# A four-layer convolution and attention chain: PSUM banks by tables per pair, and an irregular order on every engine

## What was changed

Each step of each pair gets a bank of its own from a table with one entry per pair, drawn from all eight banks, and waits are put where a bank's former reader may not be done. The loops over steps are replaced by written-out lists on all four computing engines. TensorE has 16 spare products instead of 37 (6 and 7 around the first layer and 24 in the loop become 6, 1, 1, 3, 1 and 4). The last pair's batch norm statistics are read straight from two banks. The constant products of layer 3 are put ahead of the batch norm. vals1_out and probs3_T_0 go from ScalarE to VectorE, vals3_0 from VectorE to ScalarE, h3_0 from ScalarE to VectorE, h3_1 and probs3_1 from VectorE to GpSimd. The input loads are not touched. The diff is cut to its core; the lists of TensorE are shown at their beginning and end.

```diff
--- before.py
+++ after.py
-        stats0 = sb("stats0", 128, NP, 6)
+        stats0 = sb("stats0", 128, NP + 1, 6)
...
-        K0, GRAM0, CTX_O0, MIX0, Y0, CTX0 = bank[0:2], bank[2], bank[3], bank[4], bank[5], bank[7]
-        PROJ1, VALS1, SCORE1 = bank[0], bank[1], bank[2]
-        ATT1 = [VALS1, SCORE1]
-        SCORE2 = bank[3:5]
-        SCORE3, NORM3 = bank[5:7], bank[7]
-        VALUES3 = [NORM3, SCORE3[1]]
-        ATT3 = [SCORE3[0], NORM3]
-
-        scores1_of_bank = SCORE1[:, 0:PI * CH * NP1].rearrange("p (k m) -> p k m", m=NP1)
+
+        def banks_by_pair(*numbers):
+            return [bank[n] for n in numbers]
+
+        KEYS0 = [banks_by_pair(0, 2, 4, 6, 1, 4, 7, 0), banks_by_pair(1, 3, 5, 0, 2, 3, 6, 6)]
+        GRAM0 = banks_by_pair(7, 7, 5, 5, 5, 3, 1, 3)
+        CTX0 = banks_by_pair(3, 7, 6, 2, 7, 7, 6, 2)
+        CTX_O0 = banks_by_pair(5, 0, 2, 1, 5, 0, 7, 4)
+        MIX0 = banks_by_pair(6, 1, 0, 4, 4, 1, 0, 3)
+        Y0 = banks_by_pair(0, 3, 2, 2, 5, 6, 5, 2)
+
+        PROJECT1 = banks_by_pair(6, 3, 5, 0, 4, 3, 1, 6)
+        VALUES1 = banks_by_pair(1, 6, 2, 7, 3, 5, 0, 2)
+        SCORES1 = banks_by_pair(7, 2, 7, 0, 4, 1, 2, 5)
+        TRANSPOSED1 = banks_by_pair(5, 7, 4, 5, 6, 2, 6, 1)
+        ATTENDED1 = [banks_by_pair(5, 7, 7, 7, 3, 0, 6, 4), banks_by_pair(0, 2, 5, 1, 6, 1, 7, 5)]
+        PROJECT2 = banks_by_pair(5, 2, 7, 7, 3, 4, 7, 3)
+        VALUES2 = banks_by_pair(0, 3, 1, 6, 4, 1, 0, 6)
+        SCORES2 = [banks_by_pair(0, 0, 2, 3, 2, 3, 3, 3), banks_by_pair(2, 3, 4, 2, 7, 2, 5, 7)]
+        TRANSPOSED2 = [banks_by_pair(4, 3, 2, 5, 6, 3, 2, 6), banks_by_pair(4, 3, 5, 0, 3, 6, 5, 6)]
+        ATTENDED2 = [banks_by_pair(6, 3, 2, 6, 6, 7, 4, 0), banks_by_pair(7, 1, 6, 5, 0, 6, 5, 3)]
+        MEAN3 = banks_by_pair(6, 6, 7, 1, 6, 0, 2, 4)
+        VAR3 = banks_by_pair(1, 4, 6, 4, 2, 5, 0, 2)
+        PROJECT3 = banks_by_pair(4, 4, 0, 2, 7, 1, 7, 5)
+        VALUES3 = [banks_by_pair(6, 5, 2, 7, 1, 1, 6, 1), banks_by_pair(7, 7, 4, 3, 6, 0, 5, 2)]
+        SCORES3 = [banks_by_pair(5, 0, 5, 1, 2, 3, 1, 3), banks_by_pair(2, 6, 0, 0, 0, 4, 0, 7)]
+        TRANSPOSED3 = [banks_by_pair(4, 0, 0, 1, 2, 1, 6, 5), banks_by_pair(4, 5, 1, 1, 7, 3, 4, 2)]
+        ATTENDED3 = [banks_by_pair(1, 1, 2, 4, 5, 7, 0, 1), banks_by_pair(7, 3, 7, 4, 2, 4, 6, 3)]
+
...
+        weights_bank, biases_bank, bias1_bank = bank[7], bank[1], bank[0]
+        last_y0 = [Y0[NP - 1][:, 0:N], bank[4][:, 0:N]]
...
             def keys0_0_of(p):
                 pe.wait_ge(x_in[p][0], 16)
-                if p >= 1:
-                    pe.wait_ge(shift0_0_ready, p)
+                if p == 5:
+                    pe.wait_ge(shift0_0_ready, 3)
                 for j in range(CH):
-                    mm = pe.matmul(K0[0][:, j * C:(j + 1) * C], x_all[:, p * PN + 0 * N + j * 128:p * PN + 0 * N + (j + 1) * 128],
+                    mm = pe.matmul(KEYS0[0][p][:, j * C:(j + 1) * C], x_all[:, p * PN + 0 * N + j * 128:p * PN + 0 * N + (j + 1) * 128],
                                    mat("k0_T"), start=True, stop=True)
                 mm.then_inc(keys0_0_done, 1)
 
             def keys0_1_of(p):
                 if p == 0:
                     pe.wait_ge(x_in[p][1], 16)
-                if p >= 1:
-                    pe.wait_ge(shift0_1_ready, p)
+                if p == 4:
+                    pe.wait_ge(shift0_0_ready, 2)
                 for j in range(CH):
-                    mm = pe.matmul(K0[1][:, j * C:(j + 1) * C], x_all[:, p * PN + 1 * N + j * 128:p * PN + 1 * N + (j + 1) * 128],
+                    mm = pe.matmul(KEYS0[1][p][:, j * C:(j + 1) * C], x_all[:, p * PN + 1 * N + j * 128:p * PN + 1 * N + (j + 1) * 128],
                                    mat("k0_T"), start=True, stop=True)
                 mm.then_inc(keys0_1_done, 1)
...
             def residual0_of(p):
-                if p >= 1:
-                    pe.wait_ge(y0_out_ready, p)
                 pe.wait_ge(mix0_res_ready, p + 1)
+                if p == 0:
+                    pe.wait_ge(context_o0_out_ready, 2)
                 for e in range(PI):
-                    mm = pe.matmul(Y0[:, e * N:(e + 1) * N], mix0[p % 2][:, e, :], x_all[:, p * PN + e * N:p * PN + (e + 1) * N],
+                    to = last_y0[e] if p == NP - 1 else Y0[p][:, e * N:(e + 1) * N]
+                    mm = pe.matmul(to, mix0[p % 2][:, e, :], x_all[:, p * PN + e * N:p * PN + (e + 1) * N],
                                    start=True, stop=True)
-                mm.then_inc(residual0_done, 1)
+                    if e == PI - 1 or p == NP - 1:
+                        mm.then_inc(residual0_done, 1)
 
             pe.wait_ge(zeros_ready, 1)
             keep_clock(6, spare=bank[7])
             pe.wait_ge(mats_in[0], 16)
-            for s in range(NP + 5):
-                if s < NP:
-                    keys0_0_of(s)
-                if 3 <= s < NP + 3:
-                    context0_of(s - 3)
-                if s >= 5:
-                    residual0_of(s - 5)
-                if 2 <= s < NP + 2:
-                    gram0_0_of(s - 2)
-                if s < NP:
-                    keys0_1_of(s)
-                if 2 <= s < NP + 2:
-                    gram0_1_of(s - 2)
-                if 4 <= s < NP + 4:
-                    mix0_of(s - 4)
-                if 3 <= s < NP + 3:
-                    context_o0_of(s - 3)
+            keys0_0_of(0)
+            keys0_1_of(0)
+            keys0_0_of(1)
+            keys0_1_of(1)
+            keep_clock(1, spare=bank[7])
+            keys0_0_of(2)
+            keys0_1_of(2)
+            keep_clock(1, spare=bank[7])
+            keys0_0_of(3)
+            gram0_0_of(0)
+            keys0_1_of(3)
+            gram0_1_of(0)
+            keys0_0_of(4)
...
-            pe.matmul(bank[6][:, 0:C], mat("q2", CQ), mat("centre2", CQ), start=True, stop=True)
-            pe.matmul(bank[6][:, C:2 * C], mat("q3"), mat("k3"), start=True, stop=True).then_inc(weights23_done, 1)
-            pe.matmul(bank[7][:, 0:C], mat("v3"), mat("o3_T"), start=True, stop=True)
-            pe.matmul(bank[4][:, 0:1], mat("o3_T"), vec("bv3"), start=True, stop=True).then_inc(vo3_done, 1)
-            keep_clock(7, spare=bank[2])
+            pe.matmul(weights_bank[:, 0:C], mat("q2", CQ), mat("centre2", CQ), start=True, stop=True)
+            pe.matmul(weights_bank[:, C:2 * C], mat("q3"), mat("k3"), start=True, stop=True)
+            pe.matmul(weights_bank[:, 2 * C:3 * C], mat("v3"), mat("o3_T"), start=True, stop=True).then_inc(weights23_done, 1)
+            pe.matmul(biases_bank[:, 0:1], mat("o3_T"), vec("bv3"), start=True, stop=True)
+            pe.matmul(biases_bank[:, 1:2], mat("k3"), vec("bq3"), start=True, stop=True)
+            pe.matmul(biases_bank[:, 2:3], mat("q3"), vec("bk3"), start=True, stop=True)
+            pe.wait_ge(bq3_cols_ready, 1)
+            pe.matmul(biases_bank[:, 3:4], bq3_cols[:, :], vec("bk3"), start=True, stop=True).then_inc(biases3_done, 1)
+            keep_clock(3, spare=bias1_bank)
...
             def project1_of(p):
                 if p == 0:
                     pe.wait_ge(proj1_ready, 1)
-                if p >= 1:
-                    pe.wait_ge(f1_1_ready, p)
-                if p >= 1:
-                    pe.wait_ge(pooled1_ready, p)
-                pe.matmul(PROJ1[:, :], proj1_s[:, :], y0[:, p * PN:(p + 1) * PN], start=True, stop=True).then_inc(project1_done, 1)
+                if p >= 6:
+                    pe.wait_ge(vals1_out_ready, p + 1 - 6)
+                pe.matmul(PROJECT1[p][:, :], proj1_s[:, :], y0[:, p * PN:(p + 1) * PN], start=True, stop=True).then_inc(project1_done, 1)
 
...
             def attend1_of(p):
-                pe.wait_ge(probs1_T_ready, p + 1)
+                if p == 0:
+                    pe.wait_ge(f1_1_ready, 4)
+                if p == 1:
+                    pe.wait_ge(probs1_T_ready, 2)
+                if p in (1, 2):
+                    pe.wait_ge(vals1_out_ready, p + 2)
+                if p == 2:
+                    pe.wait_ge(probs1_T_ready, 4)
+                if p == 3:
+                    pe.wait_ge(vals2_out_ready, 3)
+                if p == 3:
+                    pe.wait_ge(x3_1_ready, 1)
+                if p == 4:
+                    pe.wait_ge(gmean3_ready, 1)
+                if p == 5:
+                    pe.wait_ge(gvar3_ready, 1)
+                if p == 6:
+                    pe.wait_ge(exp2_1_ready, 5)
+                if p == 7:
+                    pe.wait_ge(gvar3_ready, 4)
+                if p == 7:
+                    pe.wait_ge(exp3_0_ready, 3)
                 for e in range(PI):
                     rows = slice(e * NP1, (e + 1) * NP1)
-                    mm = pe.matmul(ATT1[e][:, 0:N], vals1[p % 2][rows, :], probs1_T[p % 2][rows, :], start=True, stop=True)
+                    mm = pe.matmul(ATTENDED1[e][p][:, 0:N], vals1[p % 2][rows, :], probs1_T[p % 2][rows, :], start=True, stop=True)
                 mm.then_inc(attend1_done, 1)
```

(377 more changed lines are left out.)

1198 lines of the change are left out of this document (926 added, 272 removed).

## The computation

```python
# L0: linear attention, residual, batch norm over (batch, pixels)
q, k, v = proj(Wq), proj(Wk), proj(Wv)           # (16, 8 heads, 16, 256)
k = softmax(k, axis=-2)
context = einsum('bhdn,bhen->bhde', k, v)
out = einsum('bhdn,bhde->bhen', q, context)
y = einsum('oc,bchw->bohw', Wo, out) + x
x = (y - mean(y)) * rsqrt(var(y) + EPS) * gamma + beta   # mean, var over (0, 2, 3)

# L1: attention against max-pooled keys and values
f = conv1x1(x, Wf, bf)                            # 16 channels, 256 pixels
g = maxpool2x2(conv1x1(x, Wg, bg))                # 16 channels, 64 pixels
v = maxpool2x2(conv1x1(x, Wh, bh))                # 64 channels, 64 pixels
x = gamma * conv1x1(v @ softmax(f.T @ g).T, Wv, bv) + x

# L2: full attention, 16 channels in q and k
qc = (q - mean(q, axis=-1)) / Cq
x = gamma * (v @ softmax(qc @ k / sqrt(Cq)).T) + x

# L3: group norm (32 groups), full attention with 128 channels
h = group_norm(x, scale, bias)
o = softmax(q.T @ k * C ** -0.5) @ v              # q, k, v from h
x = x + Wo @ o + bo
```

## Where the time went without the edit

| | before |
|---|---|
| measured time, median of 2 runs | 189.09 us (188.95 to 189.22) |
| the profiled execution's own time | 190.01 us |
| its span | 188.2 us |
| TensorE (PE) busy | 171.2 us (91%) |
| VectorE (DVE) busy | 146.9 us (78%) |
| ScalarE (ACT) busy | 111.5 us (59%) |
| GpSimd (POOL) busy | 40.2 us (21%) |
| mean granted TensorE clock | 0.981 |

### Its profile

How to read it: one execution, slowest core, us unless ns; L and a number is a source line. 1 busy time by engine, 2 the same in 40 slices (tenths; PEclk the granted TensorE clock), 3 DMA queues, 4 the chain that set the end, 5 groups by cost and what they waited for, 6 DMA issues and landing times.

```text
span 188.2 us, 2840 instructions
## 1 busy us (share of the span) xinstructions
PE 171.2 (91%) x920; PEld 129.1 (69%) x923; DVE 146.9 (78%) x467; ACT 111.5 (59%) x309; POOL 40.2 (21%) x76
## 2 busy tenths in 40 slices
PE   7899999988998897999999999999999997958954
PEld 3699999953644564777787787777866875747642
DVE  0798778556557668899999999999999998774452
ACT  2224536343728676796796796977767576544260
POOL 4144323101010405215014114114115014010000
PEclk9999999999999999999999999999999999996978
DMA  5996000000000000000010010010010010010101
GB/s 175 320 399 237 5 0 0 0 3 0 2 0 0 0 3 0 2 0 5 0 56 0 2 54 5 2 56 0 3 56 0 0 56 3 2 57 0 56 0 56
DMA packets 4335, 7.60 MB, mean 40 GB/s; under 512 B 608, under 2 KB 1248, under 8 KB 4320
## 3 DMA queue, kind: packets, MB, share of 16 engines
q1 hardware_dynamic: 3888, 7.01, 10.5%
q10 hardware_dynamic: 432, 0.40, 0.7%
HBM read 5.32 MB, written 2.10 MB: 39 GB/s over the span
## 4 chain that ended last, share of the span: by engine, by line
PE 43%; DVE 39%; ACT 7%; DMA 3%; issue 3%; POOL 2%; SPq 1%; DVEq 0%; ACTq 0%; POOLq 0%
PE bank L412 4%; DVE q_parts L1060 4%; PE bank L624 3%; DMA x_all<-x 3%; DVE k_parts L1071 3%; DVE neg L1161 2%; PE bank L500 2%; PE bank L593 2%; PE bank L467 2%; PE bank L381 2%; DVE negmax L1172 2%; PE bank L395 2%; PE bank L387 2%; DVE negmax L1076 2%; PE bank L405 2%
## 5 line engine op out<-in xcount | busy, mean ns | idle before, releaser
L1336 POOL TENSOR_TENSOR probs<-exp,rcp 128x256 f32<-128x256 f32 x8 | 4.9, 612 | 57.0 <-DVE rcp L1039 57.0
L841 ACT ACTIVATE exp<-bank,negmax 128x256 f32<-128x256 f32 x16 | 7.4, 470 | 10.7 <-DVE negmax L1172 10.7
L356 PE MATMUL bank<-zeros 128*128 128x512 bf16 x34 | 10.1, 423 | 1.5 <-DVE zeros L901 1.2
L1353 POOL TENSOR_TENSOR rstd<-var,minus_half 128x2 f32<-128x2 f32 x8 | 5.5, 690 | 22.4 <-DVE var L1136 22.4
L624 PE MATMUL bank<-probs_T,vals 128*128 128x256 f32 x32 | 10.1, 446 | 0.0
L719 ACT ACTIVATE gram<-bank 128x256 f32<-128x256 f32 x8 | 3.1, 384 | 11.4 <-PE bank L387 11.4
L631 PE MATMUL bank<-probs_T,vals 128*128 128x256 f32 x32 | 9.1, 411 | 0.0
L412 PE MATMUL bank<-x_all,mix 128*128 128x256 f32 x32 | 8.4, 384 | 0.8 <-DVE mix L953 0.8
L548 PE MATMUL bank<-probs_T,vals 128*128 128x256 f32 x32 | 8.3, 383 | 0.7 <-ACT probs_T L819 0.7
L609 PE MATMUL bank<-h,u 128*128 128x256 f32 x32 | 8.9, 400 | 0.0
L467 PE MATMUL bank<-y,proj_s 128*128 128x512 f32 x16 | 8.5, 611 | 0.3 <-ACT f L760 0.2
(11 more groups left out here) (190 smaller groups left out, 532.8 us busy)
## 6 DMA issues: line engine op xcount, KB each, us to landing
xT_all<-xT SPq DMA_DIRECT2D x8, 256.0 KB, 6.4
x_all<-x SPq DMA_DIRECT2D x7, 256.0 KB, 6.4
out<-out_all SPq DMA_DIRECT2D x7, 256.0 KB, 2.0
mats<-mats_dram SPq DMA_DIRECT2D x1, 704.0 KB, 8.4
mats<-mats_dram ACTq DMA_DIRECT2D x1, 320.0 KB, 4.1
x_all<-x SPq DMA_DIRECT2D x2, 128.0 KB, 3.3
out<-out_all SPq DMA_DIRECT2D x2, 128.0 KB, 1.7
mats<-mats_dram ACTq DMA_DIRECT2D x1, 64.0 KB, 3.1
```

What stands on the lines that cost most here:

```text
L356: pe.matmul(spare[:, :], zeros[:, 0:128], zeros[:, :], start=True, stop=True)
```

## Timing with the edit

The edit saved 7.4% of the run time.

| | before | after |
|---|---|---|
| measured time, median | 189.09 us | 174.71 us (173.78 to 178.95) |
| ratio after to before, 95% interval | | 0.9263 (0.9224 to 0.9302) |
| the profiled execution's own time | 190.01 us | 174.54 us |
| its span | 188.2 us | 172.7 us |
| PE busy | 171.2 us (91%) | 159.4 us (92%) |

The change saves 14.4 us. The prediction of 178.1 us (173 to 184.5) held the time in its range and was 3.4 us too slow.

A forecast was written before the change was run, and what follows sets the result against it. The prediction took TensorE to bound the kernel wherever its pipeline is full, with gains left at the edges. Its terms, 5 + 1.5 + 3.5 + 1.5 - 0.5 = 11 us, gave 178.1 us, range 173 to 184.5.

The forecast's parts named there:

- The full stretch has little to give: From 78 to 160 us TensorE is busy 80.12 of 82 us, so different banks can win little there.
- The spare products cost 5 us of TensorE's time: First layer's ramp: 24 spare products removed cost at most 7 us; later pairs' work replaces them, counted as 5 us.
- Earlier pairs' work fills 1.5 us of idle time in the ramp: From 56 to 78 us TensorE waits 3.0 of 22 us; earlier pairs' work should fill half, 1.5 us.
- 3.5 us of the tail: From 160 us to the end, tighter overlap of the last three pairs saves 3.5 of 8.1 us idle.
- 1.5 us at the turn after the first layer: Between first layer and rest: statistics read from the bank drop an eviction, weight scaling moves ahead; 1.5 us saved.
- The new division of labour costs 0.5 us: VectorE swaps a copy and two scalings per pair for two copies; load hardly changes, 0.5 us taken off the gain.
- Fixed orders can lose it all: 194 us: Late VectorE results stop TensorE over 1.5 us in each of eight pairs: 16 us of waits, 194 us; slower: chance 0.05.

## Afterwards

### Why the prediction was right in direction and range, and where its steps missed

**The main cause.** TensorE's idle and spare time at the two edges of the pipeline is filled with work of other pairs, which the new order does and the separate banks permit. By the two traces the time in which TensorE does no work of the problem (idle time plus spare products) falls from 27.1 us to 18.4 us. The ramp, from layer 1's first projection to the stretch in which TensorE is full, loses 4.3 us instead of 9.3 us, the tail 4.8 us instead of 8.1 us, and the full stretch between them 1.9 us in both kernels. Undone by themselves in the changed kernel, the overlap of the last two pairs is worth 2.8 us (ratio 0.9409 against 0.9263) and the new division of labour between the engines 4.7 us (0.9510 against 0.9263, in an order laid out for the new one). The ramp's 5.0 us are read from the traces and were not isolated by a run, and no run parts the banks from the order. Another 6.8 us of the 15.5 us between the two spans is not lost time but products that take longer before, of which about 3 us stand behind waits in the tail. These shares overlap and need not add up to the 14.4 us.

**"The full stretch has little to give": right.** TensorE was busy in 80.12 of 82 us before and is in 76.08 of 78 us after.

**"The spare products cost 5 us of TensorE's time": right in size and in what replaces them, wrong as a cost of their own.** The 24 spare products stood in the first steps of the pipeline of layers 1 to 3, not in the first layer, and filled 5.9 us there; the change has 21 fewer in all. With the 24 taken out alone, the kernel before took 190.91 us (ratio 1.0172, 1.0079 to 1.0266), slower and not 5 us faster. The time from layer 1's first projection to layer 2's was 10.6 us with and without the 14 that stood there: they stood in waits for ScalarE and VectorE. They also kept the clock up. Without the 24 the granted clock between 62 and 78 us was 0.89 instead of 1.00, and four records that had taken 0.63 us took 1.06 us. By the traces it is the work put in their place that saves time. The Trainium skill (TensorE: Matmul & The Clock Gate, "The HAM clock gate") says that activity releases the throttle on TensorE's clock and that its unthrottled and throttled rates are 2.4 and 1.2 GHz. These lengths fit a change between the two, since they differ by a factor of 1.7; those of an attend in the tail (1.03 and 1.92 us) differ by 1.9.

**"Earlier pairs' work fills 1.5 us of idle time in the ramp": missed.** From the first projection of layer 1 to the full stretch TensorE was idle for 3.4 us before and is for 4.3 us after. With the 5.9 us of spare products gone this makes 5.0 us, where the prediction had 5 and 1.5 us. The ramp now has a wait of its own. It is 1.6 us long at 66 us, for VectorE, and products behind it run at about half speed:

```profile
67.86 1.09 PE L689 MATMUL bank<-mats,probs 128*128 128x128 f32 x4 [1.64 <-DVE shifted L1599]
68.73 1.06 PE L578 MATMUL bank<-vg,f 128*128 128x128 f32 x4
```

**"3.5 us of the tail": right in size (3.3 us less lost, 2.8 us by the run that undid it).** But it took the whole order. On the kernel before, an earlier start of the last pair in banks of its own gained nothing (190.29 us, ratio 1.0142); with the last pair's scores also ahead of its neighbour's attends it gained about 1 us (0.9948, 0.9905 to 0.9991). The prediction also left out the slow products behind the tail's waits, although its row showed a granted clock of 0.88. Spare products put into those two waits shortened the profiled span by 2.7 us, but the measured ratio is 0.9968 (0.9933 to 1.0004), so this seems to be a loss of some executions only.

**"1.5 us at the turn after the first layer": missed.** From the end of the last products of the first layer to layer 1's first projection it took 3.5 us before and 3.2 us after. With the last statistics taken from y0 again, the changed kernel took 175.28 us against 174.71 us, ratios 0.9257 and 0.9263, which is no difference.

**Left out: the order within the first layer.** The prediction had no term for it, and no run isolates it. The start of layer 1's first projection depends on how long the slow products at the start last, so that only like profiles can be compared. Where four key records at about 9 us take 0.71 us, it starts at 42.5 to 42.7 us with the new order (three profiles), and at 44.1 us with the old one (one profile). Where they take 0.84 to 1.22 us, it starts at 44.2 to 44.9 us (three) and at 44.9 to 45.8 us (four). So by the traces the new order gives 0.7 to 1.5 us there, on average, and the rest of the 2.3 us between the two profiles shown is luck. The Trainium skill (TensorE: Matmul & The Clock Gate, "The HAM clock gate") says that the number of slow products at the start of a kernel varies from run to run. The traces agree, as at 9 us the four key records take 0.71 us in one profile of the new order and 1.02 us in another.

**"The new division of labour costs 0.5 us": wrong in sign.** It gains. With the old division, each moved operation at the place in its engine's list that its start time in the changed kernel gave it, the kernel took 179.37 us: 4.7 us more. The prediction looked at VectorE's busy time alone, which indeed hardly differs (145.7 us against 145.0 us). ScalarE has 110.1 us to do with the old division and 103.8 us with the new one, and GpSimd, which was idle for three quarters of the time, 41.2 and 55.3 us. Whether the load of ScalarE or the places decide is open, since no order was made for the old division. This step is larger than the 3.4 us by which the forecast was too slow, and the ramp's idle time and the turn, counted too high, went against it: that the sum came so near is in part luck.

**"Fixed orders can lose it all: 194 us": it did not come, but it is real.** With the same products in TensorE's order and two operations late in ScalarE's list, the kernel took 192.3 to 198.4 us (ratio 1.0257), as TensorE waited 14.2 us for them.

### What to carry to other kernels

Count spare and idle time of the busiest engine by stretch before pricing a reordering. Here the full stretch lost the same 1.9 us after it, and the lost time that was saved lay in the ramp and the tail. A filler instruction that stands in a wait cost nothing in this kernel and held the clock, so its busy time is not a saving; what it marks is room for real work. To fill a pipeline's last wait, put the next pair's scores ahead of the work of the pair in front on every engine, and give each moved operation its place in each list by when its input is ready.
